# Pieces of z with 24 and 4 rows, dense rows of W1 loaded first, other weights released by landed gathers

### What does this kernel compute?

```python
e = stack([tbl_f[ids[:, f]] for f in range(26)], axis=1)       # 512 x 26 x 64
x = layer_norm(dense @ Wd.T, gd, bd)                            # 512 x 128
y = layer_norm(einsum('bnd,ed->bne', e, Ws), gs, bs)            # 512 x 26 x 128
y = layer_norm(einsum('bne,pn->bep', y, Wsi), gsi, bsi)         # 512 x 128 x 32
T = concatenate([x[:, None, :], swapaxes(y, 1, 2)], axis=1)     # 512 x 33 x 128
Z = einsum('bnd,bmd->bnm', T, T)                                # 512 x 33 x 33
z = layer_norm(Z[:, TRIL_I, TRIL_J] @ Wl.T, gl, bl) * (arange(512) < 384)
h = concatenate([z, dense], axis=1)                             # 512 x 768
h = maximum(h @ W_top1 + b_top1, 0)                             # 512 x 512
h = maximum(h @ W_top2 + b_top2, 0)                             # 512 x 256
out = h @ W_top3                                                # 512 x 1
```

### What was edited?

Two pieces of z get one row more each, and the pieces are placed anew, so that all 128 partitions are filled where 126 were. The part of W1 that meets the dense features is loaded right behind the dense features. Each other weight transfer is released by a gather that landed: those of the interaction weights by gathers 8 to 17 of the first tile, those of the fold matrix by gathers 18 to 24, and the rest of W1 and W2, now 7 transfers in place of 2, by gathers of the second tile.

```diff
 def z_pieces():
-    pieces, at = [], 0
-    for n in range(-(-NZ // WIDE)):
-        first = max(WIDE * n - 1, 0)
-        pieces.append((WIDE * n, first, PR - first))
-    placed, at = [], {0: 0, 1: 32, 2: 60, 4: 83, 3: 97, 5: 115, 6: 123}
-    for n, (col, first, rows) in enumerate(pieces):
-        placed.append((col, first, at[n], rows))
-    return placed
+    return [(0, 0, 0, 32), (5, 4, 32, 28), (10, 8, 60, 24), (15, 14, 97, 18), (20, 19, 115, 13),
+            (25, 24, 84, 8), (30, 28, 92, 4)]
...
         LAST_ON_SP = 4
+        WEIGHTS_AFTER = 8
         REGROUPED = 16 * len(PIECES)
         DENSE = slice(DENSE_ROW, DENSE_ROW + 1)
-        FILLED = PIECES[-1][2] + PIECES[-1][3]
+        FILLED = P
...
             sp.dma_start(dense_wd[:], dense).then_inc(x_loaded, 16)
+            sp.dma_start(w1_sb[:, ZK:, :], w1[:, ZK:, :]).then_inc(dense_1_loaded, 16)
             sp.wait_ge(consts_loaded, 16)
...
             sp.dma_start(gsi_5[DENSE], gsi_q_sb[0:1, 0:WIDE]).then_inc(gsi_loaded, 16)
-            sp.wait_ge(pair_turned, 2)
-            sp.dma_start(w1_sb[:, ZK:, :], w1[:, ZK:, :]).then_inc(dense_1_loaded, 16)
+            landed = WEIGHTS_AFTER
             for col, first, at, rows in PIECES:
                 for src, qb, to, n in slot_runs(col, first, at, rows):
+                    sp.wait_ge(gathered[landed], 16)
+                    landed += 1
                     sp.dma_start(wl_sb[at:at + rows, to:to + n, :], wl_slots[src:src + rows, qb:qb + n, :]
                                  ).then_inc(wl_loaded, 16)
             sp.dma_start(wl_sb[DENSE], wl_slots[0:1, 2:2 + WIDE, :]).then_inc(wl_loaded, 16)
-            sp.wait_ge(pair_turned, 6)
             for col, first, at, rows in PIECES:
+                sp.wait_ge(gathered[landed], 16)
+                landed += 1
                 for src, qb, to, n in slot_runs(col, first, at, rows):
                     sp.dma_start(bsi_fold_sb[at:at + rows, to:to + n, :], bsi_fold[src:src + rows, qb:qb + n, :]
                                  ).then_inc(fold_loaded, 16)
             sp.dma_start(bsi_fold_sb[DENSE], bsi_fold[0:1, 2:2 + WIDE, :]).then_inc(fold_loaded, 16)
-            sp.wait_ge(pair_turned, 9)
-            sp.dma_start(w1_sb[:, 0:ZK, :], w1[:, 0:ZK, :]).then_inc(top_loaded, 16)
-            sp.wait_ge(pair_turned, 12)
-            sp.dma_start(w2_sb[:], w2).then_inc(top_loaded, 16)
+            for c in range(ZK):
+                sp.wait_ge(gathered[2 * c], 32)
+                sp.dma_start(w1_sb[:, c, :], w1[:, c, :]).then_inc(top_loaded, 16)
+            for c in range(HK):
+                sp.wait_ge(gathered[2 * (ZK + c)], 32)
+                sp.dma_start(w2_sb[:, c, :], w2[:, c, :]).then_inc(top_loaded, 16)
...
             def layer_1(i):
                 pe.wait_ge(z_t_ready, ZK * (i + 1))
                 if i == 0:
-                    pe.wait_ge(top_loaded, 32)
+                    pe.wait_ge(top_loaded, 16 * (ZK + HK))
```

### What did one profiled run look like?

One profiled execution on the slowest core, in us unless ns is written; L12 is line 12 of the kernel. 1 busy time (PEld: TensorE's weight loads), 2 busy tenths in 40 slices (PEclk: granted clock), 3 DMA queues, 4 the chain that ended last, 5 costly groups with the idle time before them and its releaser, 6 DMA issues.

```text
span 201.1 us, 4483 instructions
## 1 busy us (share of the span) xinstructions
PE 152.7 (76%) x1791; PEld 102.0 (51%) x1791; DVE 110.6 (55%) x227; ACT 84.3 (42%) x178; POOL 99.4 (49%) x108
## 2 busy tenths in 40 slices
PE   0717728997987568999989789999979995039474
PEld 0616324454546437347956654668656575013363
DVE  1589700561978866175668836878687646000210
ACT  2001002636284692415377733937744457200311
POOL 3777877777777777777777777750000000000000
PEclk9999965899999997579999999999988999757979
DMA  6317832154111112211111221110020000200000
GB/s 212 101 26 208 139 86 66 51 194 131 26 29 29 28 29 71 48 26 26 29 26 29 58 63 26 29 29 2 8 59 3 0 3 0 47 20 0 0 0 0
DMA packets 5805, 9.86 MB, mean 49 GB/s; under 512 B 2493, under 2 KB 2701, under 8 KB 5686
## 3 DMA queue, kind: packets, MB, share of 16 engines
q1 hardware_dynamic: 2410, 6.11, 10.6%
q0 software_dynamic: 3328, 3.41, 7.9%
q10 hardware_dynamic: 48, 0.06, 0.2%
HBM read 8.30 MB, written 0.00 MB: 41 GB/s over the span
## 4 chain that ended last, share of the span: by engine, by line
PE 52%; ACT 9%; DMA 9%; DVE 9%; issue 9%; POOL 6%; SPq 2%; ACTq 1%; DVEq 0%
PE ps_m L1101 8%; PE ps_j L1038 7%; PE ps_m L1118 7%; PE ps_p L1056 6%; POOL emb L365 6%; PE ps_z L1071 5%; DMA emb<-in_tables,row_index 5%; PE ps_u L1025 4%; DMA z_qp<-z_rows 4%; PE ps_t L1101 3%; PE ps_m L988 3%; ACT z_rows L424 3%; SPq L351 2%; PE ps_m L1081 2%; PE ps_m L1126 2%
## 5 line engine op out<-in xcount | busy, mean ns | idle before, releaser
L365 POOL DMA_INDIRECT emb<-in_tables,row_index x104 | 99.2, 954 | 34.4 <-issue 31.4
L774 DVE TENSOR_REDUCE p_var<-sq_p 128x32 f32<-128x1024 f32 x16 | 19.5, 1218 | 29.3 <-ACT sq_p L416 29.2
L1038 PE MATMUL ps_j<-wsi_c,rows_n 128*128 128x192 f32 (+4 forms) x128 | 23.8, 335 | 2.6 <-DVE rows_n L765 2.6
L424 ACT ACTIVATE z_rows<-ps_z,consts_sb 32x264 f32<-32x264 f32 x48 | 22.5, 469 | 5.2 <-PE ps_z L1071 4.7
L1038 PEld LDWEIGHTS ps_j<-wsi_c,rows_n 128*128 128x128 f32 x128 | 21.7, 211 | 5.7 <-DVE rows_n L765 3.9
L416 ACT ACTIVATE sq_p<-ps_p 128x1024 f32<-128x1024 f32 x16 | 16.3, 1021 | 11.8 <-PE ps_p L1056 11.7
L791 DVE TENSOR_TENSOR items<-ps_p,p_rstd 128x512 f32<-128x512 f32 x32 | 20.6, 686 | 0.6
L1056 PE MATMUL ps_p<-mix,ws_g 64*128 64x512 f32 x64 | 20.0, 703 | 0.0
L1025 PE MATMUL ps_u<-gram,emb_t 64*128 64x64 f32 x208 | 16.0, 290 | 2.8 <-ACT emb_t L397 2.4
L1025 PEld LDWEIGHTS ps_u<-gram,emb_t 64*128 64x128 f32 x208 | 13.9, 197 | 6.1 <-ACT emb_t L397 2.9
L1071 PEld LDWEIGHTS ps_z<-items 128*32 128x32 f32 x1024 | 12.0, 115 | 9.4 <-issue 6.2
(11 more groups left out here) (100 smaller groups left out, 172.2 us busy)
## 6 DMA issues: line engine op xcount, KB each, us to landing
emb<-in_tables,row_index POOLq DMA_INDIRECT x104, 2.4
w_sb<-in_w SPq DMA_DIRECT2D x2, 512.0 KB, 3.6
w_sb<-in_w SPq DMA_DIRECT2D x1, 768.0 KB, 4.4
consts_sb<-in_consts SPq DMA_DIRECT2D x1, 663.0 KB, 3.9
dense_wd<-in_dense SPq DMA_DIRECT2D x1, 640.0 KB, 5.0
wl_sb<-in_wl_slots SPq DMA_DIRECT2D x1, 320.0 KB
z_qp<-z_rows SPq DMA_DIRECT2D x4, 80.0 KB
z_qp<-z_rows SPq DMA_DIRECT2D x4, 70.0 KB
```

The source lines that it names most:

```text
L365: pool.indirect_dma_start(out=emb[:, i, c, h, :], out_offset=None, in_=tables, in_offset=bass.IndirectOffsetOnAxis(ap=row_index[:, at:at + ...
L424: last = nc.scalar.activation(into, came, ACT.Copy, scale=rows_scale)
L774: nc.vector.tensor_reduce(p_var[:, s % 2, :].rearrange("p (h s) -> p h s", h=HALF), sq_p[:].rearrange("p h (s q) -> p h s q", q=PR), AX.X, ...
L1038: mm = nc.tensor.matmul(out[:, o0:o0 + nb, :], rows_n[:, i % 2, c].rearrange("p h d -> p (h d)"), wsi_c[:, SPC * c + b0:SPC * c + b0 + nb, :],
```

### How fast was the old version?

| what | value |
|---|---|
| time, median of 3 runs (lowest, highest) | 207.44 us (203.82, 207.56) |
| the profiled execution: its time, its span | 203.19 us, 201.1 us |
| TensorE busy (matmul) | 152.7 us (76%) |
| VectorE, ScalarE, GpSimd busy | 110.6, 84.3, 99.4 us |
| gathers: count, median from issue to landing | 104, 2.4 us |
| chain that ended last: share of TensorE, of DMA | 52%, 9% |

### What was predicted before the run?

The prediction took TensorE's wait for gathers, delayed by weight traffic, as the bound. From 207.4 us it took 4.5 for the earlier first mix and 1 for the clock: about 202 us, range 197.5 to 205.5 us.

### Did it help?

The kernel after takes 192.07 us, the median of 6 runs (191.31 to 193.17), beside 206.64 us for the kernel before, the median of 6 runs (203.82 to 207.72). Single executions of one kernel lie up to 9 us apart (200.81 to 209.50 us for the kernel before on one chip).

The account below looks back on a forecast made before the run.

Parts of the forecast that it names:

- The direction: Whole kernel: chances 0.55 faster by over 2%, 0.38 within 2%, 0.07 slower.
- the mechanism: Before the second batch's transposes: weight traffic delays a gather to 9.35 us, median 2.4; TensorE idles 5.1 us.
- TensorE's clock: Projection behind the first pause: a shorter pause may keep the clock up, 2.08 us against 1.13 later; 1 us counted.
- the last regrouping of z: Takes 4.49 us to land; no row shows 24 and 4 rows landing sooner than 23 and 3, so nothing counted.
- The earlier start: First mix: starts near 25 us and not at 29.5 us, about 4.5 us off the path.
- The chain did not move forward whole: Stages behind the first mix: a chain from engine to engine, expected to move forward whole; no separate size.
- The strongest way to a slower time: Fold matrix pieces wait for gathers 18 to 24; if held up by 10 us, everything waits: about 212 us.

### Why was the prediction wrong?

The forecast was 202 us; 192.07 us were measured. The direction and the mechanism were right; the gain forecast was under half of the gain measured. The step that failed is the pricing: TensorE's clock was counted as 1 us and the last regrouping of z as nothing. In the profiled executions the clock makes 2.5 us behind the first pause and 3.2 us at two later places, and the regrouping 2.0 us.

**The main cause.** The interaction weights went off in one burst of 1.26 MB, with 512 KB of W1 ahead of them, right when the gathers of the second batch were issued; a gather then took 9.35 us to land, TensorE stood idle for 5.1 us, and the instructions behind the idle time ran at half clock (0.50 from 28 to 36 us). Releasing the weights one by one by landed gathers takes both away. With the new load order alone the kernel took 195.37 us where the kernel before took 207.34 (lowest runs 194.70 and 202.15). With W1 moved to the front, the new pieces, and the burst kept, it took 201.66 us where the kernel before took 206.04; 4.4 us of the idle time stayed, and a gather took 9.34 us to land. With a pause of 6.4 us put back into the kernel after, and nothing else, it took 202.25 us where the kernel after took 192.39 beside it (lowest runs 197.56 and 191.11).

**The earlier start was sized rightly.** The prediction took 4.5 us off the path, since the first mix would start near 25 us and not at 29.5. It started at 24.83 us: 4.7 us.

**The clock was mis-sized.** The prediction saw the fall of the clock in a projection that took 2.08 us behind the pause and 1.13 us later, and counted 1 us for it. From the mix to the fold the kernel before takes 20.06 us and the kernel after 17.52: 2.5 us more for this place alone. The slow instructions behind the pause account for it: mix, small product, projection and dense product took 2.36, 0.60, 2.08 and 2.70 us, in the kernel after 1.58, 0.39, 1.13 and 1.98 us. A kernel whose pause was filled with idle products took 17.08 us for the same stretch although its mix started at 28.99 us.

Two later places were not seen at all. Behind a later wait, of 1.87 us for ScalarE in both kernels, the clock falls again, and in the kernel before it is at half during most of the first interaction. These are stretches of 10 us in the kernel before (busy time by engine, then granted clock, DMA share, GB/s):

```profile
70.00:80.00 10.00, 7.73 (x159) 5.63 (x158) 7.07 (x14) 6.28 (x13) 7.56 (x9) 0.88 0.19 46
80.00:90.00 10.00, 9.74 (x30) 3.81 (x30) 4.47 (x8) 3.31 (x7) 7.56 (x9) 0.61 0.18 42
```

and in the kernel after:

```profile
70.00:80.00 10.00, 9.35 (x87) 5.52 (x88) 3.76 (x6) 3.42 (x7) 7.56 (x9) 0.67 0.22 52
80.00:90.00 10.00, 9.99 (x139) 7.65 (x139) 7.60 (x16) 4.46 (x11) 7.56 (x9) 1.00 0.11 25
```

The first interaction takes 6.69 us in the kernel before and 4.56 us in the kernel after; from the sixth mix to the end of this interaction the lead of the kernel after grows from 5.9 to 8.9 us, by 3.0 us. Of these, 2.1 us are the interaction itself. Most of the rest is no matter of the clock: the 64 products of Z before it were issued with gaps in the kernel before, the longest of 0.35 us, and took 2.3 us, in the kernel after 1.1 us (first the kernel before, then the kernel after):

```profile
78.61 1.29 PE L1071 MATMUL ps_z<-items 128*32 128x33 f32 x51
80.25 0.73 PE L1071 MATMUL ps_z<-items 128*32 128x33 f32 x13 [0.35 <-issue]
```

```profile
73.13 1.12 PE L1072 MATMUL ps_z<-items 128*32 128x33 f32 x64
```

Near 150 us the clock falls in the kernel before alone. The mix there takes 2.43 us on the chain, in the kernel after 1.29 us (first the kernel before, then the kernel after), and the lead grows by another 1.1 us:

```profile
150.26 2.43 PE ps_j L1038 x8
```

```profile
141.52 1.29 PE ps_j L1039 x8
```

That these 3.0 and 1.1 us come from the first pause is not shown. With the new pieces alone the pause stayed at 5.5 us, and with W1 moved to the front besides at 4.4 us, yet the first interaction took 4.53 and 4.56 us. With the pause put back into the kernel after it took 6.74 us. What sets where the later falls lie was not tried.

**The end was counted as nothing, for want of a row.** The last tile's regrouping took 4.49 us to land, and the prediction gave the new pieces no gain there. The idle time before the last interaction fell from 8.3 to 6.3 us, with the new pieces alone too (6.3 us), and with pieces of 23 and 4 rows it was 8.3 us again. So the piece of 23 rows is what landed late. The DMA share and GB/s in the last two columns show it, at the end of the regrouping in the kernel before:

```profile
175.00:176.00 1.00, 0.00 (x0) 0.00 (x0) 0.00 (x0) 0.00 (x0) 0.00 (x0) 0.50 0.19 31
176.00:177.00 1.00, 0.00 (x0) 0.00 (x0) 0.00 (x0) 0.00 (x0) 0.00 (x0) 0.50 0.18 41
177.00:178.00 1.00, 0.00 (x0) 0.00 (x0) 0.00 (x0) 0.00 (x0) 0.00 (x0) 0.50 0.18 49
```

and in the kernel after, where it starts 9.8 us earlier (at 164.59 us, not 174.40):

```profile
165.00:166.00 1.00, 0.00 (x0) 0.00 (x0) 0.00 (x0) 0.00 (x0) 0.00 (x0) 0.50 0.38 87
166.00:167.00 1.00, 0.00 (x0) 0.00 (x0) 0.00 (x0) 0.00 (x0) 0.00 (x0) 0.50 0.16 51
```

In the kernel before there is a tail of 3 us at a share of 0.18 to 0.19, about 3 of 16 DMA engines, with packets of the smaller pieces among those of the 23 rows; in the kernel after a shorter one. In the trace's single packets the 23 rows leave one behind the other, 0.10 us apart, for about 2.3 us, and the 24 rows side by side within 0.4 us; with pieces of 23 and 4 rows the row of packets 0.10 us apart is back. The Trainium skill's page "DMA: Bandwidth & Descriptors", section "Why a DMA increments its semaphore by 16 and not by 1", says that a transfer is spread over the largest number of engines, at most 16, that divides the slowest dimension of both its source and its destination. By that rule 23 rows would run on 1 engine and 24 on 12; the packets, and the wait that came back with 23 rows, agree with it.

The same piece of the weights, 230 KB, seems to cost in the new order too. With the new order and the old pieces a wait of 2.00 us for a gather stood before the third batch's products, with pieces of 23 and 4 rows one of 1.49 us, and 0.34 us in the kernel after. For the first pause it is not the cause: that stayed at 5.5 us with the new pieces alone.

**The chain did not move forward whole.** Of the 7.2 us gained by the fold, 1.3 us are lost by the sixth mix (5.9 left), mostly because the kernel after waits there 1.07 us for a gather of the second tile: GpSimd's pace, 1.25 us from issue to issue, has become the bound. Added up along the two chains, the 11.5 us between the ends of the spans are 4.7 us of earlier start, 5.7 us of clock (2.5, 2.1 and 1.1), 0.9 us in the stages just before the first interaction and 2.0 us at the last regrouping, less these 1.3 us and 0.5 us in small differences. In these two executions the clock thus makes more than the earlier start.

**The sum was taken from the wrong place.** The terms were read from a profiled execution of 203.19 us and taken off the median of 207.44 us. Between the two profiled executions the gain is 11.7 us (203.19 - 191.45), between the lowest runs 12.5 us (203.82 - 191.31), between the medians 14.6 us. The mean granted clock of a run does not explain the scatter: executions of the kernel before took 200.81 us at 0.931 and 206.18 us at 0.923, and the fastest of the kernel after, 191.11 us, had 0.919. It also counts as full a first stretch in which TensorE was slow: in the kernel with W1 moved to the front and the burst kept, the projection at 33.02 us took 2.08 us while full clock was printed there. How much of the 14.6 us the clock makes by itself stays open: two more kernels with idle products in the pause, one with the old loads and the new pieces and one with the pause put back into the kernel after, did not hold it up, as 2.0 and 2.5 us of idle time were left in them.

**The strongest way to a slower time**, the fold waiting for its weights, which are now released late, did not come about: the fold began at 42.35 us, 7.2 us earlier than in the kernel before, released by ScalarE.

### What carries over to other kernels?

Here it paid to release transfers that nobody needs yet one by one, by the landing of the transfers that somebody waits for; with a burst of 1.26 MB a gather took 9.34 us to land, where the median gather lands in 2.4 us. An idle time of TensorE in a chain of dependent stages is to be priced with the slow instructions behind it, here half as much again (2.5 us beside 4.7), and from several executions, not from one profile. Row counts of a transfer are worth a look: one more row, 24 for 23, shortened a wait of 8.3 us by 2.0.

### What was not expected of the hardware?

A pause of 6.4 us put back at 25 to 31 us of the kernel after cost 9.9 us of the whole by medians, 6.5 us by the lowest runs. Executions of the kernel after lie within 191.1 and 194.6 us (10 runs), those of the kernel before within 201.1 and 209.5 us (16 runs on one chip), with no difference in the work. With the pause alone put back, the kernel after spreads over 197.6 to 206.7 us (12 runs). So taking the pause away made the kernel steadier as well as faster.
